# A 17-tap convolution from even and odd columns with sums of taps on sums of columns, the weighted features rounded in one call, and a new order

## The edit

The taps and the columns are parted into even and odd. With `E` and `O` the even and odd columns of `h`, the even taps on `E` go into `bank_b` (9 taps, 258 columns) and are copied out; the odd taps on `O` are added in the same bank (8 taps, 256 columns), which gives the even output columns. The sums of neighbouring taps on the sums of neighbouring columns go into `bank_d` (9 taps, 256 columns), and the odd output columns are that minus both others. GpSimd sums the taps in two calls, ScalarE rounds them, VectorE takes their rest. The weighted features are rounded in one call and split in one call per graph and layer. Candidate and output of the recurrent unit get a buffer for each graph. The order of the calls on TensorE, ScalarE, VectorE and GpSimd changes throughout.

```diff
-            def conv2(b, lo, hi):
-                for k in range(lo, hi):
-                    pe.wait_ge(w_split, pieces_to(C2 + (k + 1) * D))
-                    mm = mm3(bank_b, C2 + k * D, m.h_hi[:, k:k + N], m.h_lo[:, k:k + N], k == 0, k == TAPS - 1)
+            def conv_even(b, lo, hi):
+                for i in range(lo, hi):
+                    pe.wait_ge(w_split, pieces_to(C2 + (2 * i + 1) * D))
+                    mm = mm3(bank_b[:, 0:HALF + 2], C2 + 2 * i * D, m.h_hi[:, 0, i:i + HALF + 2], m.h_lo[:, 0, i:i + HALF + 2], i == 0, i == PAIRS)
+            def conv_odd(b, lo, hi):
+                if lo == 0:
+                    pe.wait_ge(conv_rounded, (4, 6)[b])
+                for i in range(lo, hi):
+                    for low, part in ((False, m.h_hi), (False, m.h_lo), (True, m.h_hi)):
+                        mm = pe.matmul(bank_b[:, 0:HALF], w(C2 + (2 * i + 1) * D, low), part[:, 1, i:i + HALF], start=False, ...)
+            def conv_sum(b, lo, hi):
+                m, out = graphs[b], bank_d[:, 0:HALF]
+                for i in range(lo, hi):
+                    hi_part, lo_part = m.s_hi[:, i:i + HALF], m.s_lo[:, i:i + HALF]
+                    if i < PAIRS:
+                        high, low = (part[i // 4][:, i % 4 * D:(i % 4 + 1) * D] for part in (pair_hi, pair_lo))
+                        pe.matmul(out, high, hi_part, start=i == 0, stop=False)
+                        pe.matmul(out, high, lo_part, start=False, stop=False)
+                        pe.matmul(out, low, hi_part, start=False, stop=False)
+                    else:
+                        mm3(out, C2 + (TAPS - 1) * D, hi_part, lo_part, False, True).then_inc(conv2_done, 1)
...
+            def round_s(b):
+                act.activation(m.s_hi[...], m.h_sum, ACT.Copy).then_inc(conv_rounded, 1)
+            def copy_even(b):
+                act.activation(conv_even[:, :], bank_b[:, 0:HALF + 1], ACT.Copy).then_inc(conv_rounded, 1)
+            def round_pairs(k):
+                act.activation(pair_hi[k]..., pair_taps(k, 1), ACT.Copy).then_inc(conv_rounded, 1)
-            def round_xy(g, c, side):
-                act.activation(graphs[c].xy_hi[:, :, :, part], graphs[c].xy[:, :, :, part], ACT.Copy).then_inc(g.hi_ready, 1)
+            def round_xy(g, c):
+                act.activation(graphs[c].xy_hi, graphs[c].xy, ACT.Copy).then_inc(g.hi_ready, 1)
...
+            def sum_pairs(k):
+                pool.tensor_tensor(pair_taps(k, 1), pair_taps(k, 1), pair_taps(k, 0), ALU.add).then_inc(bn_pow, 1)
...
             def round_h(b):
-                dve.tensor_copy(m.h_hi[:, PAD:PAD + N], m.h32).then_inc(h_hi_ready, 1)
+                dve.tensor_copy(m.h_hi[:, :, PAD // 2:PAD // 2 + HALF], m.h_sides).then_inc(h_hi_ready, 1)
+            def sum_h(b):
+                dve.tensor_tensor(m.h_sum, pairs[:, 0, :], pairs[:, 1, :], ALU.add).then_inc(h_lo_ready, 1)
+            def rest_s(b):
+                dve.tensor_tensor(m.s_lo[:, part], m.h_sum, m.s_hi[:, part].bitcast(F32), ALU.subtract).then_inc(h_lo_ready, 1)
+            def split_pairs(k):
+                dve.tensor_tensor(low, pair_taps(k, 1), high.bitcast(F32), ALU.subtract).then_inc(w_split, 1)
-            def residual_conv(b):
-                dve.scalar_tensor_tensor(xc, bank_b, bn_sc[:, 1:2], graphs[b].xT, ALU.mult, ALU.add).then_inc(pre_ready, 1)
+            def conv_shift(b):
+                dve.tensor_tensor(conv_turn[:, :], conv_even[:, 0:HALF], conv_even[:, 1:HALF + 1], ALU.subtract)...
+            def residual_even(b):
+                dve.scalar_tensor_tensor(xc_sides[:, 0, :], bank_b[:, 0:HALF], bn_sc[:, 1:2], xT_even, ALU.mult, ALU.add)...
+            def residual_turn(b):
+                dve.tensor_tensor(conv_turn[:, :], conv_turn[:, :], bank_b[:, 0:HALF], ALU.subtract)...
+                dve.scalar_tensor_tensor(xc_sides[:, 1, :], conv_turn[:, :], bn_sc[:, 1:2], xT_odd, ALU.mult, ALU.add)...
+            def residual_odd(b):
+                dve.scalar_tensor_tensor(xc_sides[:, 1, :], bank_d[:, 0:HALF], bn_sc[:, 1:2], xc_sides[:, 1, :], ALU.mult, ALU.add)...
-            def split_xy(g, c, side, at):
+            def split_xy(g, c):
...
 # VectorE's list
+            rest_x(0)
+            slot_parts()
             norm_scales()
...
-            add_bias(0)
-            slot_parts()
             slot_members()
...
-            bias_parts()
             thresholds(g1, 0, 0)
...
+            add_bias(0)
+            residual_odd(1)
             weight_x(g1, 0)
...
             mask_steep(g1, 0, 1)
+            bias_parts()
```

More of the change, by code:

```diff
@@ L146, in build_program @@
             m.x_hi, m.x_lo = rounded[:, 0:N], rounded[:, N:2 * N]
-            m.h_hi, m.h_lo = rounded[:, 2 * N:3 * N + 2 * PAD], rounded[:, 3 * N + 2 * PAD:]
-            m.xT, m.h32 = at(0, N), at(512, N)
+            m.h_hi, m.h_lo = (rounded[:, 2 * N + 2 * i * EVEN:2 * N + 2 * (i + 1) * EVEN].rearrange("p (s n) -> p s n", s=2) for i in range(2))
+            m.h_sum, m.s_hi, m.s_lo = at(512, HALF + 1), rounded[:, 2 * N + 4 * EVEN:2 * N + 5 * EVEN], rounded[:, 2 * N + 5 * EVEN:]
+            m.xT, m.h_pad, m.h32 = at(0, N), at(2560, N + 2), at(2561, N)
+            m.cand, m.yT = at(2560, N), at(3080, N)
+            m.h_sides = m.h32.rearrange("p (n s) -> p s n", s=2)
             m.score, m.score_left = at(1024, N), at(1536, N)
-            score_parts = sb(f"score_parts{b}", [P, 3, N], F32R)
-            m.score_hi, m.left_parts, m.right_parts = (score_parts[:, i, :] for i in range(3))
+            score_parts = sb(f"score_parts{b}", [P, 2, N], F32R)
+            m.score_hi, m.left_parts, m.right_parts = at(3080, N).bitcast(F32R), score_parts[:, 0, :], score_parts[:, 1, :]
             m.msg = at(2048, N).rearrange("p (t d) -> p t d", t=NT)
@@ L173, in build_program @@
         xc, t_r, t_z, hb, bz, ax, u = (wf[:, i * N:(i + 1) * N] for i in range(7))
+        pair_hi, pair_lo = ([part[:, k * N:(k + 1) * N] for k in range(2)] for part in (sb("pair_hi", [P, PAIRS * D], F32R), sb("pair_lo", [P, PAIRS * D], F32R)))
+        conv_turn, conv_even = sb("conv_turn", [P, HALF]), sb("conv_even", [P, HALF + 1])
+        xc_sides = xc.rearrange("p (n s) -> p s n", s=2)
         xc_hi, xc_lo, nm_hi, nm_lo = (sb(n, [P, N], F32R) for n in "xc_hi xc_lo nm_hi nm_lo".split())
-        cand, yT = sb("cand", [P, N]), sb("yT", [P, N])
         (small_in, rows_in, gat_in, adj25_in, slot_in, l2_in) = sems("small_in rows_in gat_in adj25_in slot_in l2_in")
@@ L260, in build_program, with pair_taps @@
         block = ctx.enter_context(nc.Block())
-        N_CONST = 14
+        def pair_taps(k, side):
+            return wf[:, C2 + 8 * k * D:C2 + 8 * (k + 1) * D].rearrange("p (k s d) -> p s k d", s=2, d=D)[:, side, :, :]
+        N_CONST = 22
         MAX_T, MAX_ALL = WP, WP + P
@@ L367, in conv2 @@
+                if hi == PAIRS + 1:
                     mm.then_inc(conv2_done, 1)
+            def conv_odd(b, lo, hi):
+                m = graphs[b]
+                if lo == 0:
+                    pe.wait_ge(conv_rounded, (4, 6)[b])
+                for i in range(lo, hi):
+                    pe.wait_ge(w_split, pieces_to(C2 + (2 * i + 2) * D))
+                    for low, part in ((False, m.h_hi), (False, m.h_lo), (True, m.h_hi)):
+                        mm = pe.matmul(bank_b[:, 0:HALF], w(C2 + (2 * i + 1) * D, low), part[:, 1, i:i + HALF], start=False,
+                                       stop=low and i == PAIRS - 1, skip_group_check=True)
+                if hi == PAIRS:
+                    mm.then_inc(conv2_done, 1)
@@ new lines, in conv_sum @@
+            def conv_sum(b, lo, hi):
+                m, out = graphs[b], bank_d[:, 0:HALF]
+                if lo == 0:
+                    pe.wait_ge(conv_rounded, (1, 5)[b])
+                    pe.wait_ge(h_lo_ready, 3 * b + 3)
+                    pe.wait_ge(exp_done, NT)
+                    ge(pe, ln0.out, NT * b)
+                for i in range(lo, hi):
+                    hi_part, lo_part = m.s_hi[:, i:i + HALF], m.s_lo[:, i:i + HALF]
+                    if i < PAIRS:
+                        pe.wait_ge(w_split, W_PAIRS + i // 4 + 1)
+                        high, low = (part[i // 4][:, i % 4 * D:(i % 4 + 1) * D] for part in (pair_hi, pair_lo))
[3 more added lines that the diff above has]
+                    else:
+                        pe.wait_ge(w_split, pieces_to(C2 + TAPS * D))
+                        mm3(out, C2 + (TAPS - 1) * D, hi_part, lo_part, False, True).then_inc(conv2_done, 1)
@@ L602, in _ @@
             conv1(0)
+            scores0(1)
             conv1(1)
+            distance(0, 0)
             messages(0)
             messages(1)
-            scores0(1)
-            distance(0, 0)
             distance(0, 1)
-            conv2(0, 0, 9)
+            conv_even(0, 0, 3)
             distance(0, 2)
-            conv2(0, 9, 17)
+            conv_even(0, 3, 6)
+            conv_even(0, 6, 9)
             distance(0, 3)
-            distance(1, 0)
```

(166 more changed lines are left out.)

258 lines of the change are left out of this document (138 added, 120 removed).

## What the kernel has to compute

```
x = layernorm(x + L0(x, adj));  x = layernorm(x + L1(x, adj))
x = layernorm(x + L2(x, adj));  x = layernorm(x + L3(x, adj))

L0:  h = relu(bn1(conv1d(xT, w1, taps=1)))            # 128 channels x 512 columns
     h = bn2(conv1d(h, w2, taps=17, pad=8))
     x_conv = relu(h + xT)
     A = exp(-dist(s, s)) * adj;  x_nmp = A @ relu(x @ w_msg + b)
     out = GRU([x_conv, x_nmp], x)
L1, L3: attention of 4 heads, softmax(leaky_relu(left_i + right_j)) over edges, times projected features
L2:  graph convolutions over node groups of the first 25 nodes
```

## Baseline

| | before |
|---|---|
| median of 3 runs | 139.73 us |
| profiled execution, its own time | 139.56 us |
| span of the slowest core (core 2) in it | 137.7 us |
| TensorE busy | 114.3 us, 83% |
| VectorE busy | 106.0 us, 77% |
| ScalarE busy | 80.8 us, 59% |
| GpSimd busy | 29.5 us, 21% |
| granted TensorE clock, cores | 0.923 to 0.968 |

### Profiler output for the unedited kernel

One profiled execution on the slowest core, in us unless ns is written; L12 is line 12 of the kernel. 1 busy time (PEld: TensorE's weight loads), 2 busy tenths in 40 slices (PEclk: granted clock), 3 DMA queues, 4 the chain that ended last, 5 costly groups with the idle time before them and its releaser, 6 DMA issues.

```text
span 137.7 us, 2914 instructions; the slowest of 8 cores (135.4 to 137.7 us)
## 1 busy us (share of the span) xinstructions
PE 114.3 (83%) x1052; PEld 83.1 (60%) x1052; DVE 106.0 (77%) x310; ACT 80.8 (59%) x157; POOL 29.5 (21%) x52
## 2 busy tenths in 40 slices
PE   0699999999999999989999799988956996979200
PEld 0338888757748867867895338885433765868200
DVE  0159399988999992357978979989877788798990
ACT  4093939364431146999604589944699956997000
POOL 6800000130003000400030410472215412102350
PEclk9999999999999999999999955999995599999955
DMA  4999997600000000000000000000000000000004
GB/s 120 199 275 234 357 249 246 181 2 5 0 0 0 0 5 2 0 0 0 5 0 0 7 0 0 0 5 0 0 5 0 0 0 2 7 5 0 0 21 133
DMA packets 5838, 7.11 MB, mean 52 GB/s; under 512 B 403, under 2 KB 4160, under 8 KB 5824
## 3 DMA queue, kind: packets, MB, share of 16 engines
q1 hardware_dynamic: 5824, 6.93, 18.2%
HBM read 6.41 MB, written 0.52 MB: 50 GB/s over the span
## 4 chain that ended last, share of the span: by engine, by line
PE 53%; ACT 16%; DVE 15%; issue 6%; POOL 4%; DMA 3%; ACTq 1%; SPq 0%; DVEq 0%
ACT big L866 11%; PE bank_b L319 5%; PE bank_b L321 5%; PE bank_b L320 5%; PE bank_c L375 5%; PE gat_ps L516 4%; DVE stats L1193 3%; DMA wf<-in_weights 3%; POOL rs L1018 2%; DVE early L1204 2%; PE bank_b L332 1%; ACT early L858 1%; PE bank_c L461 1%; PE bank_a L479 1%; PE bank_c L450 1%
## 5 line engine op out<-in xcount | busy, mean ns | idle before, releaser
L516 PE MATMUL gat_ps<-early,big 128*128 128x66 f16 x512 | 16.7, 193 | 0.8 <-DVE big L1283 0.8
L1016 POOL TENSOR_SCALAR rs<-mv 128x1 f32<-128x1 f32 (+3 forms) x14 | 4.4, 313 | 60.4 <-DVE mv L1198 60.3
L516 PEld LDWEIGHTS gat_ps<-early,big 128*128 128x128 fp8e5 x512 | 16.0, 97 | 1.6 <-DVE big L1283 1.3
L319 PE MATMUL bank_b<-rounded,w_hi 128*128 128x512 f32 x36 | 14.5, 402 | 0.0
L321 PE MATMUL bank_b<-rounded,w_lo 128*128 128x512 f32 x36 | 14.2, 395 | 0.0
L320 PE MATMUL bank_b<-rounded,w_hi 128*128 128x512 f32 x36 | 14.2, 394 | 0.0
L1018 POOL TENSOR_TENSOR rs<-rs,mhalf 128x1 f32<-128x1 f32 (+3 forms) x14 | 12.4, 885 | 1.2
L1283 DVE TENSOR_TENSOR big<-big,mask 128x512 uint32<-128x512 uint32 x16 | 11.5, 739 | 1.2 <-ACT big L866 1.0
L507 PE MATMUL gat_ps<-early,minus_mask 128*128 128x132 f16 x128 | 10.8, 246 | 1.5 <-DVE early L1305 1.2
L866 ACT ACTIVATE big<-gat_ps,pb 128x512 fp8e5<-128x512 f32 x16 | 9.7, 693 | 2.5 <-PE gat_ps L485 2.5
L507 PEld LDWEIGHTS gat_ps<-early,minus_mask 128*128 128x128 fp8e5 x128 | 9.2, 108 | 3.2 <-issue 3.2
(11 more groups left out here) (311 smaller groups left out, 266.5 us busy)
## 6 DMA issues: line engine op xcount, KB each, us to landing
big<-in_adjT SPq DMA_DIRECT2D x2, 1024.0 KB, 13.0
l_w<-in_l_w SPq DMA_DIRECT2D x2, 640.0 KB, 5.0
wf<-in_weights SPq DMA_DIRECT2D x2, 576.0 KB, 10.0
early<-in_xT SPq DMA_DIRECT2D x2, 256.0 KB, 4.3
wf<-in_weights SPq DMA_DIRECT2D x1, 512.0 KB, 8.3
out<-early SPq DMA_DIRECT2D x4, 128.0 KB, 2.1
wf<-in_weights SPq DMA_DIRECT2D x1, 192.0 KB, 3.5
consts<-in_consts SPq DMA_DIRECT2D x1, 137.0 KB, 3.7
```

The source lines that it names most:

```text
L319: pe.matmul(out, w(wc, 0), hi, start=first, stop=False)
L516: mm = pe.matmul(gat_ps[:, it, h * XY:(h + 1) * XY], m.s[:, h, jt, it * P:(it + 1) * P], part[:, jt, h, :], start=False, stop=(jt == NT - ...
L1016: pool.tensor_scalar(graphs[b].rs[:, part], graphs[b].mv[:, part, 1], EPS, None, ALU.add).then_inc(ln.ve, 1)
```

## Measured

The kernel now needs 2.5% less time.

| | before | after |
|---|---|---|
| median | 139.53 us (4 runs) | 136.33 us (4 runs, 135.37 to 136.74) |
| ratio after to before | | 0.9747, 95% interval 0.9714 to 0.9781 |
| profiled execution, its own time | 139.56 us | 136.59 us |
| span of its slowest core | 137.7 us (core 2) | 134.8 us (core 0) |
| span of core 2, its clock | 137.7 us, 0.924 | 132.6 us, 0.929 |

The kernel became 2.5% faster, some 3.5 us by the ratio; 1.3 us had been forecast. Core 0 of the profile after ran at a clock of 0.892, lower than the 0.928 to 0.953 of the others, so core 2 is read in both traces.

The account below looks back on a forecast made before the run. It took VectorE to become the limit before 54 us and ScalarE to be it from 54 to 68 us; 139.7 - 1.0 (products) - 0.3 (gaps) = 138.4 us, range 135.9 to 141.6 us.

Parts of the forecast that it names:

- The products on the path: Convolution on TensorE, busy without a gap from 14 to 54 us: shorter products save 2.0 us per graph, 4.0 us in all.
- the weight loads would not hold up short products: Convolution on TensorE: 128-column products with own loads go out every 0.11 us, so loads should not hold up 256 columns.
- VectorE becomes the limit, and most of the gain is not collected: Before 54 us, VectorE gains 5.8 us of calls and becomes the limit; only 1.0 us of TensorE's 4.0 us counts.
- VectorE near its limit: VectorE, idle only 1.3 + 2.0 us between 26 and 54 us, becomes the limit before 54 us with 5.8 us added.
- The price of the added calls: VectorE, each graph: seven added calls of 256 columns at 0.42 us, one of 0.74 us dropped, +2.2 us.
- ScalarE is the limit behind the first score row: From 54 to 68 us ScalarE is the limit, 13.74 of 14 us busy.
- The single rounding brings nothing: Weighted features, four stages: one rounding saves perhaps 0.2 us each, but the rest's wait for the whole takes it back.
- The new order closes a few tenths of gaps later: Later stages: the new order may close a few tenths of gaps, 0.3 us.
- The way it could have ended slower: Added VectorE calls delay the first graph's features, 3 us exposed against 1 us gained: 141.7 us; chance of slower 0.28.

## Looking back

### Why the prediction was right in direction and wrong in size

**The main cause of the 2.5%.** The convolution takes TensorE less time, and TensorE has no gap between 14 and 54 us. With the 17-tap convolution of before put back into the new order the kernel took 139.79 us, 1.0003 of the kernel before: the whole gain is gone. With 42 products (5.0 us) added to the changed kernel 2.9 us came back in the slowest core and 3.8 us in the mean span of the eight cores. The gain also needs VectorE's list to be rearranged: with four pieces of it (the second graph's mask, the first graph's bias sum, the bias parts and the slot parts) put back to their old places 1.1 us of the 3.5 us were lost again (2.3 us of 4.0 us in the mean span).

**The products on the path (right; the term was mis-sized).** The prediction priced a product of 256 columns at 0.128 us, half of a product of 512 plus 0.01 us, so 10.0 us a graph in place of 12.0 us. In the trace after they start every 0.119 us: 78 x 0.119 = 9.3 us against 51 x 0.2325 = 11.9 us. TensorE gained 2.6 us per graph, 5.2 us in all, not 4.0 us. Of these, 4.9 us fall ahead of the first score row, the first product of the matrix from which ScalarE makes the steep scores (84 products of 512 columns there before, 123 of 256 to 258 after), which came 4.0 us earlier on core 2; where the other 0.9 us went was not taken apart. That the weight loads would not hold up short products was right: a load lasts 189 ns in its record, and one is issued every 119 ns.

The Trainium skill, page "TensorE: Matmul & The Clock Gate", section "Step-by-step: what each phase is for", says that the next weights are loaded while the present product runs; the trace agrees, by the two numbers just given. The Trainium skill, page "TensorE: Matmul & The Clock Gate", section "Back-to-back issue gap", gives for an isolated product at full clock N / 2.4 + 2.5 ns, from which an estimate is 109 ns for 256 columns and 216 ns for 512. The trace has 119 and 232 to 235 ns for these rounded float32 products, so the measurement decides.

**VectorE becomes the limit, and most of the gain is not collected (the step that failed).** The prediction let 1.0 us of 4.0 us through; measured were 3.5 us. It set 5.8 us of added VectorE calls against 5.1 us of room up to 54 us: 3.3 us in which VectorE was idle between 26 and 54 us, and 1.8 us freed by moved calls. Three terms were wrong.

- It left out the stretch from 14 to 26 us, where VectorE was idle for another 2.25 us (busy 9.75 of 12 us) and where the sum of columns, its rest and the rests of the summed taps now stand: busy 11.44 us there.
- It counted two of the moved pieces (the slot parts and the bias parts, 1.8 us). The second graph's mask (1.23 us, now from 47.9 us on) and the bias sum of the first graph (0.69 us, now at 51.6 us) also went to the first score row or behind it. That makes 5.6 us of idle time and 3.7 us of moved calls, 9.3 us of room.
- It charged all of the 5.8 us to this room. The last five added calls of the second graph (2.3 us by their records) start at 49.6 to 53.8 us in the trace after, behind the first score row (48.57 us), in a stage in which VectorE had been busy for only 6.17 of 12.63 us.

So VectorE's work from 14 us to the first score row did not grow: it was busy for 33.98 of 38.52 us before and is busy for 33.19 of 34.57 us after. The idle time fell from 4.5 to 1.4 us while the stretch became 4.0 us shorter. VectorE's waits between 12 and 60 us fell from 8.5 to 2.3 us.

The moved calls mattered: with the four pieces put back to their old places the kernel took 137.88 us, 0.9828 of before, and TensorE waited for VectorE for 2.5 us between 14 and 60 us, against 0.4 us in the changed kernel.

**VectorE near its limit (right, but it was full and not overfull).** Twelve calls made twice (5.6 us by their records) cost 3.8 us, 139.62 us: after the change VectorE has little room left up to the first score row. But with ten of the added calls cut to one column, so that these parts of the convolution are not computed, the kernel took 135.62 us, only 0.6 us less, with overlapping intervals (0.4 us less in the mean span). The two engines are close to balance.

The price of the added calls, 0.42 us each, was close. A call of 256 columns is recorded with 0.41 us, and the next one can start 0.34 us after it (26.00 and 26.34 us in the trace after), but the four calls there that belong together take 1.80 us from start to start, 0.45 us each. All seven take 2.9 us in the first graph and 2.6 us in the second, where the prediction has 2.9 us. The Trainium skill, page "Perfetto Trace Analysis", section "Optimizing Scalar/DVE Operations", says that part of a recorded duration, the acknowledgement of the write, overlaps with the next call; the trace agrees, with 0.07 us in the first of these pairs.

**ScalarE is the limit behind the first score row (right).** The stage from the first score row to the first mask sums, the first products of the weighted features with the mask, took 12.63 us before and 12.56 us after, with ScalarE busy for 12.19 and 12.06 us of it.

**The single rounding brings nothing (right).** With two calls again the kernel took 135.51 us, 0.9694 of before against 0.9747, with overlapping intervals, and the mean spans of the eight cores are equal, 132.65 and 132.61 us. ScalarE's call did shrink from twice 663 ns to 1086 ns, and nothing of it reached the end.

**The new order closes a few tenths of gaps later (not shown).** With the old convolution in the new order the time is that of before within 0.3%. Over the eight cores of the two traces 3.6 of 3.9 us are there at the first mask sums; no run tests the other 0.3 us.

**The way it could have ended slower** asked for VectorE calls that delay the first graph's features. They came 3.2 us earlier (46.55 to 43.32 us on TensorE).

### What to carry to other kernels

When a change trades the work of one full engine for work on another, count the other's idle time over the whole stretch in which the new calls may run, not only around the place of the gain, list every call that leaves that stretch, and charge to it only the new calls that stand in it; room here was 9.3 us, not 5.1 us, and 2.3 us of the 5.8 us of new calls stood behind it. When a stage becomes shorter, compare windows that end at the same point of the program, not at the same time. When two engines are both busy for over 90% of a stage, test each with an added and a removed dose: here the added doses cost 58% and 68% of themselves (some 75 to 80% in the mean span of the cores) and the removed one gave almost nothing, which is what balance looks like. When single differences are near the scatter of the slowest core, look at the mean span of all cores too.

### What the runs showed of the hardware

- Products of rounded float32 with 256 to 258 columns start every 0.119 us and those with 512 every 0.232 to 0.235 us, both at a granted clock of 1.00: cutting a product in two costs almost nothing, though each has a weight load that is recorded with 189 ns, longer than the product's own share.
- Rounding 128 x 1056 float32 to float16 took ScalarE 1086 ns in one call and 2 x 663 = 1326 ns in two; VectorE's split took 1253 ns in one and 2 x 701 ns in two. The 0.24 us and 0.15 us saved per pair did not show in the time.
- A VectorE call of 256 float32 columns is recorded with 0.41 us; the next call starts 0.34 us after its start where the two stand close (26.00 and 26.34 us), but four such calls behind one another took 1.80 us in one graph and 1.56 us in the other.
- In one execution two cores with the same start of the first mask sums (61.24 and 61.13 us) ended 2.2 us apart, with granted clocks of 0.72 and 0.91 from 93 to 111 us.
